# Fused transformer layer on one NeuronCore: first scores beside the last fills, waits on GpSimd, a last output in halves

## The chip, the cores and the metric

One NeuronCore of a Trainium2 chip runs the whole program in one launch. The metric is the device time of an execution in microseconds (us), as the median of several runs. Engines: TensorE (PE, matrix products and transposes, writes the eight PSUM banks), VectorE (DVE), ScalarE (ACT, activation functions, also issues DMAs), GpSimd (POOL), and SyncE (SP, issues DMAs). Each engine works through its own instruction list in order and waits on semaphores for the others.

## The reference

Four batches of 256 tokens with 128 features. `cond_8` mixes eight weight matrices per batch, then follow attention with 16 heads of 8 features, a mixture of two of eight experts plus a shared one, and a linear layer quantized per token. Cut to what matters:

```python
def layer(x, y):                                    # x (4, 256, 128), y = cond_8 (4, 8)
    w_b = einsum('bg,got->bot', y, weight * mask)   # conditioned weight of each batch
    h   = einsum('bnt,bot->bno', x, w_b) + bias
    Q, K, V = rope(heads(h @ Wq)), rope(heads(h @ Wk)), heads(h @ Wv)
    s   = where(causal, Q @ K.T / sqrt(8), -inf)    # 16 heads, 256 x 256
    x1  = x + (softmax(s) @ V) @ Wo
    y2  = sum over the top 2 experts of gate * mlp_e(x1) + mlp_shared(x1)   # gelu(x Wg) * (x Wu) @ Wd, inner 512
    q, scale = quantize_per_token(y2)               # amax / 127, round, clip
    wq, wscale = quantize_per_channel(L0_ffn_weight)
    return x1 + (q @ wq.T) * scale * wscale + L0_ffn_bias
```

## The kernel before

Everything stays on chip between loads and four stores. Batches run one after the other, but stages of neighbouring batches are woven together by hand: each engine has its own written-out order, and semaphores (`fill_read`, `nparts_ready`, `nm_stacked`, `parts_ready`, `mix_done` and so on) tie the orders together.

**Stages of a batch b.** `conditioned_weight` (GpSimd; batch 0 on VectorE) makes the weight. `condition(b)` (PE) and `hidden` (ScalarE) give `hT`. `projections(b)` gives Q and K in one bank and V in another; `rotary_cos` with `rotary_sin` or `rotary_swapped` (VectorE) rotate, `split` cuts the result into three bf16 parts (GpSimd in `split_ahead`, VectorE for batch 0), and DMAs stack the parts into `qst` and `kst`, 12 of 64 KB per batch. Then come the row maxima: PE makes 12 `fill`s per batch (scores of some heads, one PSUM bank each), VectorE reads each with `row_max`. `split_maxima` cuts the maxima into three bf16 parts by five small steps (`nparts`), PE transposes them (`maxima`), ScalarE copies them to `nmT` and issues the transfer that puts them as rows into `qst` (L457, `nm_stacked`), so that the product of the second pass already has the maximum subtracted. PE makes the 16 `score`s of that pass, ScalarE their exponentials (`softmax`, L463), PE the weighing with V in groups of four heads (`weigh`, L948), VectorE copies the group's sum (`raw`, L660), PE transposes it (`group_transpose`, L961), VectorE normalizes it. `project` and `attention_out` give x1 in two parts, `x_hi` (L679) and `x_lo` (L682). Then 12 expert `unit`s, with `gelu` on ScalarE and `product` on VectorE, are summed in one bank (MIX); `quantize`, `q_transposed` and `finish` give the output.

**Order around the change.** Batch 0 has two groups of maxima, of six fills each; the others have one. PE's order for batch 0 is: ten fills with `projections(1)` behind the second, `condition(2)`, `maxima(0, 0)`, the last two fills, `projections(2)`, then the loop `phase2`, in which scores 0 to 2 come first, `maxima(0, 1)` behind score 2, and score 8 waits for the second group's transfer. VectorE's order is: routing, six maxima and their split, rotation of batch 1, `expert_weights`, six maxima and their split, rotation of batch 2, `quantized_weight` (seven steps, L586 to L592), then the attention loop. GpSimd's order is: conditioned weights 1 and 2, `split_ahead(1)`, `weight_lo` of the shared expert, then per batch `expert_lo(b, 0)`, `weight_of(3)` for b = 0, `split_ahead(b + 2)`, `expert_lo(b, 1)`. SP issues the stacking, the loads of the experts (768 KB each, gated by `mix_done`) and the stores. From batch 1 on, units of batch b - 1 are interleaved with fills of batch b, and `quantize(b - 1)` runs beside the first scores of batch b.

What `keep_warm(n)` makes are products of ones into an idle bank, which nobody reads.

## Time and profile before

| | |
|---|---|
| median of three runs (181.23, 181.26, 184.42) | 181.26 us |
| profiled execution, its own time | 180.67 us |
| its span, first to last instruction | 178.9 us |
| busy share of the span: PE, DVE, ACT, POOL | 86%, 67%, 44%, 33% |
| mean granted TensorE clock | 0.984 |
| DMA | 13.33 MB, mean 75 GB/s |

The profile comes from one execution. The span leaves out what lies ahead of the first and behind the last instruction, 1.8 us here. A row of a timeline gives start, duration, engine, line, operation, the names of output and inputs, shapes, and how many instructions are merged (x2 and so on); in brackets stands the idle time ahead of it and what ended it. PEld is PE's weight load, ACTq and SPq are the queues on which these engines issue DMAs. A wait for several semaphores is put down to the one that came last.

### The profile page before, as it was taken

Reading aid. Unit: us, or ns where it says so; the run is one execution under the profiler, and the core shown is the slowest. Engines: PE = TensorE matmul, PEld = TensorE weight load, DVE = VectorE, ACT = ScalarE, POOL = GpSimd, SP = SyncE. Lnnn points to the kernel's source line nnn. Section 1 sums busy time; section 2 is a strip of 40 time slices with the busy share of each in tenths; the row PEclk is TensorE's granted clock in tenths of the full one; section 3 lists DMA queues with packets and bytes.
Section 4 is the critical chain, followed back from the end, with each engine's and each line's share of the span. In section 5 each row is a group of like instructions: output and inputs, shape, how many; then the busy total and the mean of one; then the engine's idle time right before and its main releaser. Section 6 shows DMA issues by size and latency. Waiting matters only on the chain.

```text
span 178.9 us, 3706 instructions
## 1 busy us (share of the span) xinstructions
PE 153.3 (86%) x1363; PEld 126.0 (70%) x1367; DVE 119.7 (67%) x306; ACT 79.0 (44%) x158; POOL 59.6 (33%) x51
## 2 busy tenths in 40 slices
PE   7897599718899999977999998999999799889941
PEld 7787488504565998945659987665898676679940
DVE  3878069999558993697689943769984276454363
ACT  1910543426470233864802248882233777523300
POOL 8343913999989000593220005004000500500000
PEclk9999999996999999999999999999999999999997
DMA  5803386231043033403300243010003600000001
GB/s 158 290 25 99 96 309 235 61 91 33 4 103 74 0 95 109 157 23 96 93 0 0 64 161 138 4 31 4 0 30 148 184 0 29 4 0 0 4 0 29
DMA packets 11153, 13.33 MB, mean 75 GB/s; under 512 B 1087, under 2 KB 9087, under 8 KB 11135
## 3 DMA queue, kind: packets, MB, share of 16 engines
q1 hardware_dynamic: 9248, 11.62, 20.9%
q10 hardware_dynamic: 1887, 1.48, 2.6%
q8 instruction: 11, 0.18, 0.4%
q14 instruction: 7, 0.06, 0.1%
HBM read 9.32 MB, written 0.52 MB: 55 GB/s over the span
## 4 chain that ended last, share of the span: by engine, by line
PE 56%; DVE 24%; DMA 11%; issue 4%; ACTq 2%; ACT 1%; SPq 0%; DVEq 0%
PE bank L841 16%; PE bank L877 11%; PE bank L948 6%; DVE nmax L639 6%; DMA qst<-nmT 5%; PE bank L930 4%; PE bank L901 4%; DMA xT_sb<-in_xT 4%; PE bank L931 3%; ACTq L287 2%; PE bank L898 2%; PE bank L961 2%; PE bank L805 2%; DMA kst<-parts 2%; DVE oT_raw L660 2%
## 5 line engine op out<-in xcount | busy, mean ns | idle before, releaser
L400 POOL TENSOR_TENSOR w_lo<-expert,w_hi 128x1024 fp32r<-128x1024 f32 x8 | 18.8, 2354 | 78.2 <-ACT w_hi L473 78.2
L448 ACT ACTIVATE gact<-bank 128x256 f32<-128x256 f32 x48 | 18.4, 383 | 48.5 <-PE bank L841 47.0
L639 DVE TENSOR_REDUCE nmax<-bank 128x2 f32<-128x512 f32 (+1 forms) x48 | 31.5, 682 | 6.2 <-PE bank L901 6.2
L463 ACT ACTIVATE probs<-bank 128x384 f32<-128x384 f32 x64 | 27.9, 494 | 14.7 <-PE bank L933 13.6
L841 PE MATMUL bank<-x_hi,w_hi 128*128 128x256 f32 x96 | 31.1, 326 | 1.8 <-ACT gact L448 1.1
L841 PE MATMUL bank<-x_lo,w_hi 128*128 128x256 f32 x96 | 26.6, 283 | 0.2
L841 PE MATMUL bank<-x_hi,w_lo 128*128 128x256 f32 x96 | 26.7, 280 | 0.0
L630 DVE SCALAR_TENSOR_TENSOR act_<-bank,gate_w,gact 128x256 f32<-128x256 f32 x32 | 15.4, 482 | 8.3 <-ACT gact L448 8.0
L841 PEld LDWEIGHTS bank<-x_hi,w_hi 128*128 128x128 f32 x96 | 18.1, 189 | 4.1 <-ACT gact L448 1.7
L930 PE MATMUL bank<-mask_sb,ident_bf 128*128 128x256 bf16 x64 | 18.1, 283 | 3.3 <-DMA qst<-nmT 1.6
L830 PE MATMUL bank<-ones 128*128 128x128 f32 x130 | 19.6, 302 | 1.0 <-POOL ones L386 1.0
L901 PE MATMUL bank<-kst,qst 128*128 128x256 bf16 (+1 forms) x128 | 18.2, 246 | 2.2 <-DMA kst<-parts 2.0
L877 PE MATMUL bank<-expert,act_ 128*128 128x128 f32 x128 | 19.4, 274 | 0.0
L830 PEld LDWEIGHTS bank<-ones 128*128 128x128 f32 x130 | 18.4, 216 | 1.3 <-POOL ones L386 1.0
L841 PEld LDWEIGHTS bank<-x_lo,w_hi 128*128 128x128 f32 x96 | 17.7, 188 | 1.0 <-DVE x_lo L682 1.0
L841 PEld LDWEIGHTS bank<-x_hi,w_lo 128*128 128x128 f32 x96 | 18.2, 189 | 0.0
L931 PE MATMUL bank<-qst,kst 128*128 128x256 bf16 x64 | 17.9, 280 | 0.0
L877 PEld LDWEIGHTS bank<-expert,act_ 128*128 128x128 f32 x128 | 16.9, 190 | 0.0
L898 PE MATMUL bank<-mask_sb,ident_bf 128*128 128x256 bf16 (+1 forms) x44 | 13.4, 305 | 1.7 <-DVE nmax L639 1.3
L633 DVE TENSOR_TENSOR act_<-bank,gact 128x256 f32<-128x256 f32 x16 | 6.8, 425 | 12.1 <-ACT gact L448 10.6
L948 PE MATMUL bank<-probs,val 128*32 128x256 f32 (+1 forms) x256 | 14.3, 344 | 0.0
L933 PE MATMUL bank<-qst,kst 128*128 128x128 bf16 x64 | 14.3, 224 | 0.0
(125 smaller groups left out, 253.2 us busy)
## 6 DMA issues: line engine op xcount, KB each, us to landing
expert<-in_experts SPq DMA_DIRECT2D x8, 768.0 KB, 4.4
qst<-parts SPq DMA_DIRECT2D x24, 64.0 KB
kst<-parts SPq DMA_DIRECT2D x18, 64.0 KB
shared_sb<-in_shared SPq DMA_DIRECT2D x1, 768.0 KB, 4.8
out<-res SPq DMA_DIRECT2D x4, 128.0 KB, 1.8
kst<-parts ACTq DMA_DIRECT2D x6, 64.0 KB
cw_sb<-in_cw ACTq DMA_DIRECT2D x1, 256.0 KB, 3.2
cw_sb<-in_cw SPq DMA_DIRECT2D x1, 256.0 KB, 3.6
```

The lines of the kernel that those rows point to most:

```text
L400: nc.gpsimd.tensor_tensor(w_lo[:, k], w[:, 0:2 * I], w_hi[:, k].bitcast(F32), ALU.subtract)\
L448: nc.scalar.activation(gact[:, u % 2], GATE[:, 0:S], ACT.Gelu_apprx_tanh).then_inc(gelu_ready, 1)
L463: nc.scalar.activation(probs[:, h % PSLOTS], ST_BANK[h % 3][:, 0:384], ACT.Exp, scale=ISQ).then_inc(exp_ready, 1)
L639: nc.vector.tensor_reduce(nmax[:, t, first:first + heads], S_BANK[f % 4][:].rearrange("p (h k) -> p h k", h=heads), AX.X, ALU.max, negate= ...
L830: pe.matmul(idle[:, 0:128], ones[:], ones[:], start=True, stop=True)
L841: return pe.matmul(dst[:, 0:S], w[:, k, col:col + 128], x[:], start=start, stop=stop)
L877: ins = pe.matmul(MIX[:, 128 * t:128 * t + 128], act_[:, u % 2, 128 * t:128 * t + 128], w[:, 2 * I + 128 * c:2 * I + 128 * c + 128], start ...
L898: pe.matmul(dst[:, :, 128 * t:128 * t + 128], ident_bf[:], mask_sb[:, 0, 0:heads, :], start=True, stop=False, skip_group_check=True)
L901: ins = pe.matmul(dst[:, i, :], qst[:, b, first + i, 128 * t:128 * t + 128], kst[:, b, first + i, 0:128 * (t + 1)], start=False, stop=(i = ...
L930: pe.matmul(diag, ident_bf[:], mask_sb[:, 1, 0:2, :], start=True, stop=False, skip_group_check=True)
L931: pe.matmul(dst[:, 0:S], kst[:, b, h, 0:128], qst[:, b, h, :], start=False, stop=False, skip_group_check=True)
L948: ins = pe.matmul(OT_BANK[j % 2][32 * i:32 * i + 32, cols], val[:, b, t, h, :], probs[:, h % PSLOTS, first:first + cols.stop - cols.start] ...
```

## The change

1. The first batch's scores use other banks (3, 2, 7 instead of 3, 0, 2), its second six fills only banks 1 and 0, its maxima are transposed through bank 6 instead of 7, the quantized weight's transpose goes to bank 1. PE issues scores 0 to 2 between the last fills; `projections(2)` move into the loop behind score 5, the second group of maxima behind score 7. On ScalarE the first maxima go ahead of `hidden(2)`, and `values(2)` with the second maxima behind the eighth exponential.
2. On VectorE the quantized weight moves ahead of the first maxima, batch 2's rotation behind the first normalization and `expert_weights` behind the second.
3. GpSimd waits for the quantized weight ahead of `weight_of(2)`, for the first parts of the maxima ahead of `split_ahead(1)`, for the second ahead of that split's last two steps, and for `quantize(b - 1)` ahead of `split_ahead(3)`. `split_ahead(2)` goes behind `expert_lo(0, 1)`.
4. SP issues the second expert's load of a batch only when the maxima have been stacked.
5. The first load of x covers one batch instead of two, the late one three; the last layer's weight is loaded on ScalarE's queue.
6. The last output is made and stored in two halves of 128 tokens (`last_output`), the second by ScalarE's queue.

```diff
+        FIRST_ST_BANK = (bank[3], bank[2], bank[7])
-        WQT, WSCALE = bank_bf[7][:, 0:D], bank[7][:, D:2 * D]
+        WQT, WSCALE = bank_bf[1][:, 0:D], bank[1][:, D:2 * D]
+        LAST_QT, LAST_FFN = (bank_bf[7], bank_bf[3]), (bank[0], bank[2])
-            return bank_bf[7] if b == 0 else bank_bf[3]
+            return bank_bf[6] if b == 0 else bank_bf[3]
+        def fill_bank(b, f):
+            return S_BANK[f % 2] if b == 0 and f >= FILLS // 2 else S_BANK[f % 4]
...
-            for h in range(0 if b == 0 else 3, H + PV_LAG + 2):
+            for h in range(3, H + PV_LAG + 2):
-                if b == 0 and h == 2:
+                if b == 0 and h == 5:
+                    yield "projections", AHEAD
+                if b == 0 and h == HALF - 1:
                     yield "maxima", 1
...
-                                   ("x", xT_sb[:, 0:2 * S], xT[:, 0:2 * S]), ("aw", aw[:], attn_w),
+                                   ("x", xT_sb[:, 0:S], xT[:, 0:S]), ("aw", aw[:], attn_w),
...
                 at_least(sp, mix_done, UNITS * (b - 1) + C * (k + 1) if b else 0)
+                if b > 0 and k == 1:
+                    sp.wait_ge(nm_stacked, 16 * (group_number(b, 0) + 1))
...
-            sp.dma_start(fw_sb[:], fw).then_inc(ld["fw"], 16)
-            store(B - 1)
-            sp.wait_ge(stored, 16 * B)
+            sp.wait_ge(res_ready, B)
+            sp.dma_start(out[B - 1][:, 0], res[:, 0]).then_inc(stored, 16)
+            sp.wait_ge(stored, 16 * (B + 1))
...
             eng.wait_ge(parts_ready, 3 * b + 2)
+            if b == 1:
+                eng.wait_ge(nparts_ready, 2)
...
             weight_of(1)
+            pool.wait_ge(wqbf_ready, 1)
             weight_of(2)
+            pool.wait_ge(nparts_ready, 1)
             split_ahead(1)
...
                 if b == 0:
                     weight_of(3)
-                if b + AHEAD < B:
+                    expert_lo(0, 1)
+                    split_ahead(AHEAD)
+                elif b + AHEAD < B:
+                    pool.wait_ge(q_ready, b)
                     split_ahead(b + AHEAD)
-                expert_lo(b, 1)
+                if b > 0:
+                    expert_lo(b, 1)
...
-            nc.scalar.dma_start(xT_sb[:, 2 * S:B * S], xT[:, 2 * S:B * S]).then_inc(x_late, 16)
+            nc.scalar.dma_start(xT_sb[:, S:B * S], xT[:, S:B * S]).then_inc(x_late, 16)
+            nc.scalar.dma_start(fw_sb[:], fw).then_inc(ld["fw"], 16)
...
+                if b == 0:
+                    maxima(0, 0)
+                    expert_hi(0, 0)
                 ahead = b + AHEAD < B
                 if ahead:
                     hidden(b + AHEAD)
...
                     softmax(b, h)
-                    if b == 0 and h == 0:
+                    if b == 0 and h == HALF - 1:
+                        values(AHEAD)
                         maxima(0, 1)
                 expert_hi(b, 1)
             for u in range(UNITS):
                 gelu(B - 1, u)
+            act.wait_ge(res_ready, B + 1)
+            nc.scalar.dma_start(out[B - 1][:, 1], res[:, 1]).then_inc(stored, 16)
...
+            def interleaved(ops):
+                n[0] += 1
+                ops(0).then_inc(dve_step, 1)
+                n[0] += 1
+                ops(1).then_inc(dve_step, 1)
+            def last_output():
...
+                for ops in (reduce, step, inverse, scaled, rounded):
+                    interleaved(ops)
+                for t in range(QT):
+                    dve.wait_ge(dve_step, n[0] - 1 + t)
+                    nc.vector.tensor_scalar(q_bf[:, t], q_tok[:, 1, t], -ROUND, None, ALU.add).then_inc(q_ready, 1)
+                for t in range(QT):
+                    dve.wait_ge(qtr_done, B + t)
+                    nc.vector.tensor_copy(q_T[:, 128 * t:128 * t + 128], LAST_QT[t][:, 0:128]).then_inc(qT_ready, 1)
+                for t in range(QT):
+                    dve.wait_ge(ffn_done, B + t)
+                    link(nc.vector.scalar_tensor_tensor(fin[:, t], LAST_FFN[t][:, 0:D], qstat[:, 1, t:t + 1],
+                                                        wscale[:], ALU.mult, ALU.mult))
+                    nc.vector.tensor_tensor(res[:, t], fin[:, t], fin2[:, t], ALU.add).then_inc(res_ready, 1)
...
             routing()
+            quantized_weight()
...
-                    expert_weights()
-                if b == 0:
-                    quantized_weight()
...
                         normalize(b, i)
+                        if b == 0 and i == 0:
+                            rotary_cos(AHEAD)
+                            rotary_sin(AHEAD)
+                        if b == 0 and i == 1:
+                            expert_weights()
...
+                if b == 1 and f == 0:
+                    pe.wait_ge(wqT_ready, 1)
+                if b == 0 and f >= FILLS // 2:
+                    pe.wait_ge(fill_read, f - 1)
...
-            keep_warm(22)
+            keep_warm(20)
             condition(1)
-            keep_warm(4)
-            for f in range(FILLS - 2):
+            keep_warm(6)
+            for f in range(FILLS // 2 + 2):
                 fill(0, f)
-                if f == 1:
+                if f == 3:
                     projections(1)
...
                 if b == 0:
-                    for f in range(FILLS - 2, FILLS):
-                        fill(0, f)
+                    fill(0, 8)
+                    condition(AHEAD)
+                    fill(0, 9)
+                    score(0, 0)
+                    score(0, 1)
+                    fill(0, 10)
+                    score(0, 2)
+                    fill(0, 11)
```

## Rows read from the trace of the kernel before

**Rows 1.** The page, part 4: chain that ended last, shares by engine.

```profile
PE 56%; DVE 24%; DMA 11%; issue 4%; ACTq 2%; ACT 1%; SPq 0%; DVEq 0%
```

**Rows 2.** Timeline of VectorE, 20 to 57 us: start, duration, line, operation, [idle before].

```profile
21.95 1.29 DVE L639 TENSOR_REDUCE nmax<-bank 128x4 f32<-128x512 f32 x2 [4.47 <-PE bank L901]
...
28.09 0.17 DVE L654 TENSOR_TENSOR nrest<-nrest,nparts 128x16 f32<-128x16 f32 x1
...
29.98 1.14 DVE L580 TENSOR_TENSOR gate_w<-gexp,ginv 128x8 f32<-128x8 f32 x1
...
35.86 2.19 DVE L654 TENSOR_TENSOR nrest<-nrest,nparts 128x16 f32<-128x16 f32 x1
...
38.91 1.39 DVE L611 TENSOR_TENSOR roped<-bank,rope_sb 64x512 f32<-64x512 f32 x2
...
41.04 1.50 DVE L589 TENSOR_SCALAR wdiag<-ident,wstat 128x128 f32<-128x128 f32 x1
...
55.61 0.42 DVE L679 TENSOR_TENSOR x_hi<-bank,xT_sb 128x256 fp32r<-128x256 f32 x1 [0.19 <-PE bank L982]
...
56.40 0.42 DVE L682 TENSOR_TENSOR x_lo<-x1T,x_hi 128x256 fp32r<-128x256 f32 x1
```

**Rows 3.** Timeline of GpSimd, 35 to 52 us.

```profile
35.67 2.35 POOL L400 TENSOR_TENSOR w_lo<-shared_sb,w_hi 128x1024 fp32r<-128x1024 f32 x1
...
45.75 1.27 POOL L365 TENSOR_TENSOR roped<-roped 128x512 f32<-128x512 f32 x1
...
50.90 0.61 POOL L374 CAST parts<-rest 128x512 bf16<-128x512 f32 x1
```

**Rows 4.** Busy time by stretch: stretch, its length, busy us, granted clock, DMA share, GB/s.

```profile
40.00:41.00 1.00, 0.63 (x4) 0.51 (x5) 0.90 (x4) 1.00 (x3) 0.92 (x2) 0.50 0.42 108
```

**Rows 5.** Timeline of TensorE, 33 to 48 us.

```profile
33.18 1.10 PE L805 MATMUL bank<-hT,aw 128*128 128x256 f32 x4 [0.18 <-DVE nmax L639]
...
34.98 0.27 PE L930 MATMUL bank<-mask_sb,ident_bf 128*128 128x256 bf16 x1 [0.25 <-DVE nmax L639]
...
42.08 1.48 PE L948 MATMUL bank<-probs,val 128*32 128x256 f32 x16
...
46.52 0.86 PE L948 MATMUL bank<-probs,val 128*32 128x256 f32 x16
...
47.93 0.44 PE L961 MATMUL bank<-ident,oT_raw 128*128 128x128 f32 x2
```

**Rows 6.** Timeline of ScalarE, 20 to 40 us: the two issues of batch 0's maxima.

```profile
31.51 0.80 ACTq L457 DMA_DIRECT2D qst<-nmT  x1
...
39.04 0.73 ACTq L457 DMA_DIRECT2D qst<-nmT  x1
```

**Rows 7.** The page, part 6: DMA issues, count, KB each, median us to landing.

```profile
out<-res SPq DMA_DIRECT2D x4, 128.0 KB, 1.8
```

**Rows 8.** The chain in order of time, batch 3's maxima: start, us, what.

```profile
137.57 5.06 DMA qst<-nmT
```

**Rows 9.** Timeline of ScalarE: exponentials of batch 2, then the first of batch 3.

```profile
111.25 2.40 ACT L463 ACTIVATE probs<-bank 128x384 f32<-128x384 f32 x6 [0.28 <-PE bank L933]
...
143.16 0.49 ACT L463 ACTIVATE probs<-bank 128x384 f32<-128x384 f32 x1 [0.59 <-PE bank L933]
```

**Rows 10.** Timeline of VectorE: the same scaling in quantize(0) and quantize(1).

```profile
77.71 1.73 DVE L696 TENSOR_SCALAR q_tok<-y_tok,qstat 128x128 f32<-128x128 f32 x2
...
112.29 0.61 DVE L696 TENSOR_SCALAR q_tok<-y_tok,qstat 128x128 f32<-128x128 f32 x2
```

**Rows 11.** Timeline of TensorE: the transposes of batch 0's quantized tokens.

```profile
81.47 0.28 PE L991 MATMUL bank<-ident_bf,q_bf 128*128 128x128 bf16 x2 [2.15 <-DVE q_bf L699]
```

**Rows 12.** Timeline of ScalarE, the start: batch 0's hidden activation.

```profile
9.03 0.47 ACT L434 ACTIVATE hT<-bank,cbias_sb 128x256 f32<-128x256 f32 x1 [0.40 <-PE bank L795]
```

**Rows 13.** Timeline of VectorE, the last output: its first and last instruction.

```profile
172.20 0.42 DVE L692 TENSOR_REDUCE qstat<-bank 128x2 f32<-128x256 f32 x1 [0.80 <-PE bank L877]
...
176.18 0.42 DVE L718 TENSOR_TENSOR res<-fin 128x256 f32<-128x256 f32 x1
```

## The prediction and its working

> **What bounds the kernel now.** I read the page's chain first, then the chain in order of time, then each engine's timeline around the steps that the diff touches. The chain is TensorE (PE) for 56% and VectorE (DVE) for 24% [rows 1], but that mean hides two kinds of stretch. Where expert units run, PE is the limit and the diff changes nothing. Between the first fills and batch 0's first expert unit DVE is the limit, and there the diff does most of its work.
>
> The reader should look at DVE up to 57 us [rows 2]. Two instructions are far too long for their shapes: the second `nrest` step (L654, 16 elements per partition) takes 2.19 us, and `wdiag` (L589, 128 elements) 1.50. The first ends at 38.05, and GpSimd's 2.35 us subtraction at 38.02 [rows 3]: a DVE instruction with two operands in SBUF, or a scaling from SBUF to SBUF, stands still until the GpSimd instruction beside it ends. In the other group of maxima the same step took 0.17 [rows 2]. `gate_w` (L580, 1.14) is a third victim. On DVE's queue behind `nrest` stand batch 2's rotation (three instructions of 0.69, two are shown) and the seven steps of the quantized weight, and only then the first copy of `oT_raw`, which PE needs. PE starves meanwhile: its granted clock is 0.50 (1.2 GHz) from 40 to 41 [rows 4], and the first weighing costs 1.48 instead of 0.86 [rows 5].
>
> **Batch 0, step by step.** *First half.* The second projection now follows fill 3, so four maxima are read ahead of it and two behind it; their parts are ready at 28.4 as they are now [rows 2]. No gain taken.
>
> *What leaves DVE's queue.* `expert_weights` leaves the place ahead of the second six maxima: 1.14 and two small steps like the 0.17, so 1.5 us [rows 2]. The quantized weight moves into the 4.47 us in which DVE waits for the first fill [rows 2]; seven steps of at most 0.3 (the undisturbed scaling in [rows 10]) make 2.1 us, hidden by that gap. If the cover were gone they would cost those 2.1. GpSimd waits meanwhile (`wqbf_ready`); behind that wait stands `weight_of(2)`, some two us later, which nobody asks for before `condition(2)` near 30. The two `nparts_ready` waits keep GpSimd out of both chains of maxima, so L654 goes back to 0.17: 2.0 us. Batch 1's last parts come about 1 us later, needed at 47.
>
> *The first hop.* From the end of the `nrest` chain to the issue of the nmT transfer it takes 0.9 (38.05 to 39.04, less the cast) [rows 2, 6], so the first issue comes at 29.3. How long does the transfer take? Bounds: 1.8 for a small store [rows 7] and 5.06 for the same transfer while an expert's 768 KB move [rows 8]. I take 2.3, nearer the small one in size, and the expert loads of batch 0 have nearly drained by then. Score 0 runs at 31.6 while fills 10 and 11 are open in banks 0 and 1. That is the overlap. The last maxima end near 34 and the second parts are ready at 35 instead of 38.2.
>
> *The second hop* is the price. Scores 0 to 7 come first: eight exponentials of 0.40 [rows 9], `projections(2)` between scores 5 and 6 (1.10 and a shorter pair, 1.4) [rows 5], one weighing (0.8) and 0.5 of start. The eighth exponential ends at 31.6 + 5.9 = 37.5. ScalarE then does `values(2)` and the copy (0.4 each, no more than an exponential) and issues; with 2.3 for the hop, score 8 comes at 40.6, with PE empty for some 3.5 us. Before, this hop was covered by scores 3 to 7.
>
> *The rotation lands elsewhere.* After the score (0.3) and the first transpose (0.45) DVE normalizes (0.55), does batch 2's rotation (2.1 [rows 2]) and only then copies the second `oT_raw` (0.4); with 0.2 of hand-overs the second transpose runs at 40.6 + 4.0 = 44.6, against 47.93 [rows 5]. From there to `x_hi` the old trace needs 7.7 [rows 2, 5]. `expert_weights` and the copies of the quantized weight now sit on DVE in that stretch, beside GpSimd's fourth conditioned weight, and batch 1's first fill waits for the copies: I take 0.4, between 0 and 2 (one held instruction). `x_hi` at 52.7 instead of 55.61: **2.9 gained**.
>
> *What moves into its place.* `split_ahead(2)` on GpSimd now stands behind `expert_lo(0, 1)`, so its six instructions run from about 51.5 to 57 instead of 45.75 to 51.5 [rows 3]: beside `x_lo` (L682, both operands in SBUF, 0.42 now [rows 2]), on which the first unit waits. Bounds 0 and one GpSimd instruction, 1.27 [rows 3]; **0.4 lost**. SP's stacking of batch 2 moves with it and ends some 2 us ahead of batch 1's first expert load.
>
> **Batch 1.** `quantize(0)` is the same collision: its pair of `q_tok` scalings takes 1.73, that of the next pass, with GpSimd idle, 0.61 [rows 10]. PE waits 2.15 for `q_bf` [rows 11]. With GpSimd behind `q_ready` the chain ends ahead of that transpose: **2.1 gained**. Behind this wait stands `split_ahead(3)`, 2.5 us later, whose stacking nobody needs for another 25. But it now runs beside the addition into `res` (two SBUF operands) in the attention loop: bounds 0 and 1.27, **0.3 lost**.
>
> The Trainium skill (SBUF — State Buffer, section Who interferes with whom) says that the port pair shared by these engines is held for a whole instruction, and that a VectorE instruction with two SBUF inputs collides with a GpSimd instruction that reads SBUF. The row of L654, which ends 0.03 us after GpSimd's subtraction, agrees. Taken strictly the rule speaks against this change too, since the moved splits read SBUF in every step: that is rival 2.
>
> **Batches 2 and 3.** The second expert load is issued together with the nmT transfer, which takes 4.55 and 5.06 (two such, the longer is shown [rows 8]). With `load_expert(b, 1)` behind `nm_stacked` it should take 2.3, and the first score is held by nothing. The first exponential then starts when its table is loaded, so what counts is ScalarE's idle time: 0.28 behind the first exponential in both, and 0.59 ahead of it in batch 3 [rows 9]. **0.3 and 0.9 gained.** The load comes 2 us later for a use ten us on; behind the wait on SP stand `stack(3)` and the stores, none urgent. In batch 1 the first score sits behind projections and the table load: nothing.
>
> **Start and end.** One more DMA issue on ScalarE (at most 0.73 [rows 6]) stands ahead of its slot fills, which were done 0.40 before `hT` could start [rows 12]. That margin is what an earlier landing of the halved `xT` could have gained; the issue uses it up: **0.05 lost**, between 0 and 0.33. The last output takes 4.4 us from the first reduction (172.20) to the end of the last addition (176.60) [rows 13]. In halves, the second half's links hide behind the first's and `fin2` is done before the last sum, but each half adds a fixed cost and the last issue goes by ScalarE: **0.4 gained**, between 0 and 1.
>
> **Sum.** -2.9 + 0.4 - 2.1 + 0.3 - 0.3 - 0.9 + 0.05 - 0.4 = -5.9 (rounded). The profiled execution took 180.67 us: 174.8. The median of the runs shown, 181.26, is 0.6 above it, so I forecast **175.4**, 3.2% less.
>
> **Rivals.** (1) *The hop stays long.* Two hops in series stand open on PE in batch 0. At 5.06 each they add 5.5, and batches 2 and 3 gain nothing (1.2): 182. At 3.5 each: 177.8. For it: the first is issued when batch 0's expert loads are just draining. Against: before, score 0 at 34.98 was released by a maximum and not by its transfer [rows 5], issued at 31.51 [rows 6], so that one took under 3.5. Chance 0.12, around 178.
>
> (2) *The lock only moves.* `x_lo` and `res` wait for a whole GpSimd instruction each (0.9 beyond my terms) and `expert_weights` for two (0.8): 178.0 at worst, 177 likely. For it: L654 and L589 show just that. Against: by my times these places fall on GpSimd's short instructions or their ends. Chance 0.17.
>
> (3) *It doesn't do what it says.* Scores beside fills bring nothing because the second hop and the rotation set the end, and `x_hi` stays at 55.6: 178.3. For it: PE's 3.5 us without work are as long as the stall removed. Chance 0.10.
>
> (4) *The other sign: PE's clock.* PE had been almost without work before the 0.50 of [rows 4]; the new empty stretch ahead of score 8 may bring it again. For 3 us that costs 1 to 1.5 of PE work, which hides behind the rotation. If the clock stayed at 1.2 GHz through the 10 us of attention that follow, PE's work there would nearly double (1.48 against 0.86 [rows 5]): +8 to +10, 183 to 185. It decides once the low clock takes over 6 us of PE's work more than now. Against: the weighing at 46.52 ran at full speed again [rows 5] under no heavier load. Chance 0.05.
>
> My own forecast, 173 to 177, has 0.56.
>
> **How the numbers follow.** The low ends (nothing held, hops of 1.8, 1 us at the end) give 173.0, rival 2's worst and slower hops up to 178.6; that leaves out rival 4 and the worst of rival 1. About 2% can be told from no change here: 177.6. Below it lie my forecast and most of rival 2 (0.56 + 0.15) and a third of rivals 1 and 3 (0.07): faster 0.78. The rest of these is within 2%: 0.17. Slower by over 2%: 0.05.
>
> **What would show it.** Both L654 rows of batch 0 at 0.2 and `wdiag` at 0.2 to 0.3 near 18; score 0 near 31.6 with fill 10 behind it; score 8 near 40.6; `x_hi` at 52.7; no wait of PE for `q_bf`; nmT hops of 2 to 3 us in batches 2 and 3. Wrong if score 8 comes after 42, if L682 or the addition into `res` lasts over 1 us, or if the granted clock is below 1 past 46.

## The result and the profile after

The changed kernel takes **172.67 us** (median of 4 executions, 171.46 to 175.15) beside 181.95 of the kernel before on the same chip: ratio 0.948, 95% interval 0.9389 to 0.9572, **5.2% faster**. Forecast were 175.4 us and a range whose low end is 173.0. Now and then an execution of either kernel is some 2 to 4 us longer as a whole; the ratios leave these out, and the median of e7 in the table below holds two of them. The profiled execution took 171.46 us, 1.2 less than the median; so the changed kernel was run and profiled once more (e13 below): 172.73 us (172.36 to 173.01), ratio 0.9485 (0.9412 to 0.9557), profiled at 172.36.

The page, part 4, the chain that ended last. Against [rows 1] TensorE rose from 56% to 69%, VectorE fell from 24% to 13%, and the transfers fell from 11% to 3%.

```profile
PE 69%; DVE 13%; ACTq 5%; ACT 5%; DMA 3%; issue 3%; DVEq 0%
```

The timeline of VectorE, whose columns are those of [rows 2]:

```profile
25.70 1.29 DVE L665 TENSOR_REDUCE nmax<-bank 128x2 f32<-128x512 f32 x2 [1.33 <-PE bank L990]
...
27.66 0.18 DVE L680 TENSOR_TENSOR nrest<-nrest,nparts 128x16 f32<-128x16 f32 x1
...
34.02 0.17 DVE L680 TENSOR_TENSOR nrest<-nrest,nparts 128x16 f32<-128x16 f32 x1
...
41.35 1.39 DVE L637 TENSOR_TENSOR roped<-bank,rope_sb 64x512 f32<-64x512 f32 x2
42.77 0.43 DVE L686 COPY oT_raw<-bank 128x256 f32<-128x256 f32 x1
...
51.34 0.42 DVE L705 TENSOR_TENSOR x_hi<-bank,xT_sb 128x256 fp32r<-128x256 f32 x1 [0.20 <-PE bank L1071]
...
52.13 0.42 DVE L708 TENSOR_TENSOR x_lo<-x1T,x_hi 128x256 fp32r<-128x256 f32 x1
...
73.14 0.61 DVE L721 TENSOR_SCALAR q_tok<-y_tok,qstat 128x128 f32<-128x128 f32 x2
...
78.14 0.54 DVE L743 TENSOR_TENSOR res<-fin 128x256 f32<-128x256 f32 x1
...
163.58 0.49 DVE L764 TENSOR_REDUCE qstat<-bank 128x1 f32<-128x128 f32 x2 [0.20 <-PE bank L962]
...
167.29 0.29 DVE L799 TENSOR_TENSOR res<-fin 128x128 f32<-128x128 f32 x1
```

Both `nrest` steps take 0.17 or 0.18 where one took 2.19 [rows 2]; the scaling in `quantize(0)` takes 0.61 where it took 1.73 [rows 10]; `x_lo` stays at 0.42. GpSimd, below, has the waits in brackets that the change gave it (the first, second and fourth row; the third, without one, comes up again with e13):

```profile
19.34 1.90 POOL L365 TENSOR_TENSOR wtmp<-cw_sb,y_sb 128x1024 f32<-128x1024 f32 x1 [1.54 <-DVE wq_bf L618]
...
34.54 1.16 POOL L388 TENSOR_TENSOR rest<-rest,parts 128x512 f32<-128x512 f32 x1 [1.28 <-DVE nparts L681]
...
52.26 1.31 POOL L383 TENSOR_TENSOR rest<-roped,parts 128x512 f32<-128x512 f32 x1
...
74.54 1.27 POOL L378 TENSOR_TENSOR roped<-roped 128x512 f32<-128x512 f32 x1 [2.74 <-DVE q_bf L724]
```

TensorE's timeline has score 0 (30.99), fill 10 behind it (31.54), score 8 behind the second hop (39.50), the first weighing behind that, the second transpose (43.26, in [rows 5] 47.93), and the transposes of `q_bf` with no wait where [rows 11] had 2.15:

```profile
30.99 0.27 PE L1019 MATMUL bank<-mask_sb,ident_bf 128*128 128x256 bf16 x1
...
31.54 0.27 PE L987 MATMUL bank<-mask_sb,ident_bf 128*128 128x256 bf16 x1
...
39.50 0.28 PE L1019 MATMUL bank<-mask_sb,ident_bf 128*128 128x256 bf16 x1 [3.03 <-DMA qst<-nmT]
...
40.65 1.51 PE L1037 MATMUL bank<-probs,val 128*32 128x256 f32 x16
...
43.26 0.69 PE L1050 MATMUL bank<-ident,oT_raw 128*128 128x128 f32 x2
...
74.86 0.28 PE L1080 MATMUL bank<-ident_bf,q_bf 128*128 128x128 bf16 x2
```

ScalarE issues the two hops of batch 0 (the transfers `qst<-nmT` of its two groups of maxima) at 28.82 and 37.33 ([rows 6]: 31.51 and 39.04), and seven exponentials of batch 2 now run back to back where [rows 9] had a gap:

```profile
28.82 0.80 ACTq L478 DMA_DIRECT2D qst<-nmT  x1
...
37.33 0.73 ACTq L478 DMA_DIRECT2D qst<-nmT  x1
...
103.30 2.76 ACT L484 ACTIVATE probs<-bank 128x384 f32<-128x384 f32 x7
```

One table carries what follows. It has, from the profile of each kernel, the start of `x_hi` of batch 0, the stretches from one batch's `x_hi` to the next, and the tail from the last `x_hi` to the end of the span; ahead of them the median time. The experiments ran on four chips, on which the median of the kernel before lay between 181.4 and 182.9, so a difference of under 1 us between medians of two chips says nothing by itself.

| kernel | us | x_hi of batch 0 | to batch 1 | to batch 2 | to batch 3 | tail |
|---|---|---|---|---|---|---|
| before | 181.26 | 55.61 | 36.20 | 32.21 | 32.23 | 22.65 |
| after | 172.67 | 51.34 | 33.53 | 31.56 | 31.17 | 22.00 |
| e13 after, again | 172.73 | 52.38 | 33.53 | 31.56 | 31.14 | 21.99 |
| e1 no parts waits | 172.65 | 52.32 | 33.53 | 31.59 | 31.15 | 22.01 |
| e2 no q wait | 175.75 | 52.09 | 36.94 | 31.56 | 31.16 | 22.05 |
| e3 no load gate | 174.26 | 52.11 | 34.50 | 32.11 | 32.02 | 22.06 |
| e4 scores behind fills | 172.99 | 53.12 | 33.53 | 31.54 | 31.16 | 21.95 |
| e5 before, waits alone | 176.85 | 54.51 | 34.36 | 31.56 | 31.16 | 22.71 |
| e6 projections early | 172.94 | 52.78 | 33.53 | 31.59 | 31.14 | 21.96 |
| e7 undivided output | 173.81 | 51.36 | 33.53 | 31.56 | 31.16 | 22.89 |
| e8 rotation early | 172.81 | 52.17 | 34.25 | 31.59 | 31.12 | 21.97 |
| e9 hidden layer first | 172.92 | 52.06 | 34.38 | 31.57 | 31.14 | 22.05 |
| e10 second maxima early | 171.28 | 51.13 | 34.22 | 31.57 | 31.14 | 22.04 |
| e11 idle products | 172.04 | 51.19 | 34.56 | 31.57 | 31.14 | 21.94 |
| e12 x_lo free | 173.09 | 51.74 | 33.82 | 31.56 | 31.14 | 21.94 |
| e14 e8 and e11 | 171.33 | 50.59 | 34.22 | 31.59 | 31.13 | 21.97 |
| e15 e8, e10, e12 | 170.81 | 50.66 | 33.65 | 31.59 | 31.13 | 21.97 |
| e16 e15, weights later | 168.97 | 48.77 | 33.53 | 31.56 | 31.13 | 22.11 |
| e17 fills first | 176.78 | 56.58 | 33.55 | 31.56 | 31.15 | 21.96 |

Where an experiment leaves them alone, the two stretches behind batch 1 repeat within 0.05 us and the tail within 0.2. Batch 0 of the same kernel moves by 1.0 (51.34 and 52.38). So effects behind batch 0 can be read off the table, and those in batch 0 need rows of their own.

### The profile page after: what moved, and what is told of

It reads as the page before. It is cut to its first block, busy times and chain, and to the rows that moved or that the text cites. A ratio compares the mean times of both kernels' runs of the same rounds, so it can differ in the third digit from the quotient of the medians.

```text
span 169.6 us, 3692 instructions
## 1 busy us (share of the span) xinstructions
PE 150.8 (89%) x1349; PEld 124.9 (74%) x1353; DVE 111.7 (66%) x313; ACT 78.3 (46%) x158; POOL 59.9 (35%) x51
## 3 DMA queue, kind: packets, MB, share of 16 engines
q10 hardware_dynamic: 2175, 1.74, 3.3%
## 4 chain that ended last, share of the span: by engine, by line
PE 69%; DVE 13%; ACTq 5%; ACT 5%; DMA 3%; issue 3%; DVEq 0%
PE bank L926 19%; PE bank L962 12%; PE bank L1037 8%; PE bank L1019 6%; PE bank L990 5%; PE bank L1020 4%; DVE nmax L665 4%; PE bank L987 3%; ACTq L298 3%; PE bank L889 2%; PE bank L1050 2%; PE bank L1022 2%; DMA kst<-parts 2%; PE bank L1071 1%; DVE oT_raw L686 1%
## 5 line engine op out<-in xcount | busy, mean ns | idle before, releaser
L915 PE MATMUL bank<-ones 128*128 128x128 f32 x116 | 17.7, 308 | 1.0 <-POOL ones L401 1.0
L915 PEld LDWEIGHTS bank<-ones 128*128 128x128 f32 x116 | 16.7, 223 | 1.2 <-POOL ones L401 1.0
```

The costliest lines, as they stand in the source:

```text
L915: pe.matmul(idle[:, 0:128], ones[:], ones[:], start=True, stop=True)
```

## The experiments

### Which waits carry it (e1, e2, e3, e5)

e1 takes GpSimd's waits for the quantized weight and for the maxima's parts out of the changed kernel.

```diff
             weight_of(1)
-            pool.wait_ge(wqbf_ready, 1)
             weight_of(2)
-            pool.wait_ge(nparts_ready, 1)
             split_ahead(1)
...
-            if b == 1:
-                eng.wait_ge(nparts_ready, 2)
```

> The changed kernel without three of GpSimd's new waits: the one on the quantized weight ahead of weight_of(2), and the two on the parts of the maxima (nparts_ready 1 and 2) around and in split_ahead(1). All else stays, the order of VectorE's and TensorE's work too. Theory A (most of the gain in batch 0 is VectorE's steps no longer held beside GpSimd's): the steps of the first or of the second split_maxima, 0.17 to 0.2 us each now, show one or two rows of over 1 us again, x_hi of batch 0 goes from 51.34 to 53.0 or later, and the time is 1.5 to 3 us above the changed kernel's. Rival B (the gain comes from the order of work, the scores beside the fills above all): a step or two is held, but x_hi of batch 0 stays within 0.7 us of 51.34, and so does the time.

Measured: 172.65 us, ratio 0.9516 (0.9464 to 0.9569), the changed kernel's time. The hold (a VectorE step that stands still beside a GpSimd instruction) is back all the same. From e1's timeline of VectorE, of GpSimd and of TensorE:

```profile
33.20 1.14 DVE L673 CAST nparts<-nmax 128x16 bf16<-128x16 f32 x1
...
35.30 2.21 DVE L677 CAST nparts<-nrest 128x16 bf16<-128x16 f32 x1
```

```profile
33.15 1.16 POOL L386 TENSOR_TENSOR rest<-rest,parts 128x512 f32<-128x512 f32 x1
...
35.10 2.37 POOL L413 TENSOR_TENSOR w_lo<-shared_sb,w_hi 128x1024 fp32r<-128x1024 f32 x1
```

```profile
37.56 0.28 PE L996 MATMUL bank<-ident_bf,nparts 128*24 128x128 bf16 x2 [1.49 <-DVE nparts L677]
```

Each held step starts inside a GpSimd instruction and ends with it (34.34 and 34.31; 37.51 and 37.47). Together they lose 3.0 us. TensorE's transposes of these parts, though, come only 1.37 later than in the changed kernel (37.56 against 36.19), since there the parts, ready at 34.4, had waited 1.8 us for their turn in TensorE's queue. Score 8 comes 0.9 later (40.42 against 39.50), and `x_hi` at 52.32 lies between the 51.34 and 52.38 of the changed kernel's own two profiles. Theory A was right on the steps and wrong on the time: these three waits are worth under 1 us.

e2 takes away GpSimd's wait for `q_bf`, e3 SP's gate ahead of the second expert's load:

```diff
                 elif b + AHEAD < B:
-                    pool.wait_ge(q_ready, b)
                     split_ahead(b + AHEAD)
```

```diff
-                if b > 0 and k == 1:
-                    sp.wait_ge(nm_stacked, 16 * (group_number(b, 0) + 1))
```

> The changed kernel without GpSimd's wait on q_ready ahead of split_ahead(3). Theory A: split_ahead(3) starts some microseconds before 74.5 and runs beside quantize of batch 0; one of the chain's steps takes over 1 us again, TensorE waits for q_bf as in the kernel before (2.15 us there), x_hi of batch 1 is 1 to 2.2 us later and so is the time. Rival: that stall went because GpSimd's work was reordered ahead of it (split_ahead(2) earlier, expert_lo moved), the chain stays undisturbed without the wait, and the time is within 0.4 us of the changed kernel's.

> The changed kernel without SP's wait that holds the load of a batch's second expert back until that batch's first maxima are stacked. Theory (the gate shortens the hops of batches 2 and 3): the DMA from nmT to qst takes 5 to 6 us again in batches 2 and 3, ScalarE or TensorE waits there for 0.3 to 0.6 us as before, and the time is 0.7 to 1.2 us above the changed kernel's. Rival (the hop got its room in batches 2 and 3 by other means, or lies hidden): within 0.3 us.

e2: 175.75 us (ratio 0.9682, 0.9633 to 0.9731), 3.1 above the changed kernel. The chain is held again in four of its steps, most of all in these two:

```profile
74.93 1.73 DVE L720 TENSOR_SCALAR q_tok<-y_tok,qstat 128x128 f32<-128x128 f32 x2
...
77.43 1.20 DVE L723 TENSOR_SCALAR q_bf<-q_tok 128x256 bf16<-128x256 f32 x1
```

The stretch to batch 1 is 36.94 against 33.53. Of these 3.41 us, 0.78 belong to `x_lo` (1.20 us there in place of 0.42; see e13). The wait is worth the other **2.63**. The chain itself, from `y_tok` to the end of `q_bf`, takes 5.28 us where it took 2.58 in the changed kernel, and VectorE's copy of the first raw group stands behind it.

e3: 174.26 us (0.959, 0.9543 to 0.9638), 1.6 above. In its chain in order of time the hops of batches 2 and 3 are long again:

```profile
100.19 4.46 DMA qst<-nmT
...
132.28 4.84 DMA qst<-nmT
```

TensorE waits for them ahead of score 0, here in e3 and then in the kernel before; in the changed kernel it does not:

```profile
104.69 0.28 PE L1017 MATMUL bank<-mask_sb,ident_bf 128*128 128x256 bf16 x1 [0.47 <-DMA qst<-nmT]
...
137.16 0.28 PE L1017 MATMUL bank<-mask_sb,ident_bf 128*128 128x256 bf16 x1 [0.81 <-DMA qst<-nmT]
```

```profile
109.99 0.28 PE L930 MATMUL bank<-mask_sb,ident_bf 128*128 128x256 bf16 x1 [0.55 <-DMA qst<-nmT]
...
142.67 0.28 PE L930 MATMUL bank<-mask_sb,ident_bf 128*128 128x256 bf16 x1 [1.03 <-DMA qst<-nmT]
```

In the changed kernel SP's wait for the same two hops ends 2.3 us behind their issue (98.42 to 100.7 and 130.01 to 132.3).

The stretches grow by 0.55 and 0.85 (32.11 and 32.02 against 31.56 and 31.17): the gate is worth **1.40**. Batch 1's 0.97 there is `x_lo` (1.39 us), not the gate.

e5 puts waits alone into the kernel before, in its own order of work. (The wait for the first parts of the maxima is not among them, and the one for the quantized weight stands ahead of `weight_of(3)`.)

```diff
             eng.wait_ge(parts_ready, 3 * b + 2)
+            if b == 1:
+                eng.wait_ge(nparts_ready, 2)
...
                 if b == 0:
+                    pool.wait_ge(wqbf_ready, 1)
                     weight_of(3)
+                else:
+                    at_least(pool, q_ready, b if b + AHEAD < B else 0)
...
+                if b > 0 and k == 1:
+                    sp.wait_ge(nm_stacked, 16 * (group_number(b, 0) + 1))
```

> The kernel before with the change's waits alone, in its own order of work: GpSimd waits for the quantized weight ahead of weight_of(3), for the second parts of the maxima inside split_ahead(1), and for q_bf ahead of split_ahead(3); SP holds the second expert's load of batches 1 to 3 back for the first stacked maxima. Theory A (collisions are most of the gain): q_bf's 2.15 us wait in batch 1 goes, one of the held steps of the second split_maxima too, and the time falls by 3 us or more from that of before, to 178 or below. Rival B (overlap and order are most of it): the waits alone give 1 to 2.5 us in batch 1 and nothing in batch 0, since GpSimd then only comes later, into other steps; the time is 179 or above, and could even rise where weight_of(3) waits for the quantized weight, which this kernel makes late.

Measured: 176.85 us, ratio 0.9713 (0.9635 to 0.9791). The stretches to batches 2 and 3 are those of the changed kernel (31.56 and 31.16), and to batch 1 it is 34.36, with `x_lo` at 1.25 in it. So from batch 0's `x_hi` to batch 3's the waits are the whole gain. In batch 0 they bring 1.10, of which 0.5 is a start that came earlier in that run (`hT` at 8.53 against 9.03); the rival's sentence holds there, GpSimd's products now hold the quantized weight's steps (1.74 and 2.39). The other 2 to 3 us of batch 0 need the new order. Within that order, the other banks, the earlier quantized weight and the later `expert_weights` were not taken out one by one.

### Which part of the order carries batch 0 (e17, e9, e4, e6)

e17 puts fills 8 and 9 with the third hidden layer ahead of the first maxima on TensorE; e9 puts the hidden layer alone ahead, on ScalarE too.

```diff
-                if b < B:
-                    maxima(b, 0)
                 if b == 0:
                     fill(0, 8)
                     condition(AHEAD)
                     fill(0, 9)
+                if b < B:
+                    maxima(b, 0)
+                if b == 0:
                     score(0, 0)
```

```diff
-                if b == 0:
-                    maxima(0, 0)
-                    expert_hi(0, 0)
                 ahead = b + AHEAD < B
                 if ahead:
                     hidden(b + AHEAD)
+                if b == 0:
+                    maxima(0, 0)
+                    expert_hi(0, 0)
...
```

> The changed kernel with the first maxima on TensorE behind fill 8, condition(2) and fill 9, as in the kernel before, in place of ahead of them; ScalarE's order stays. Theory (the maxima had been held by fills that wait for VectorE to read their banks: fill 8 starts at 29.89 behind a wait of 1.51 us): the copy to nmT goes from 28.41 to about 31.2, score 0 from 30.99 to about 33.8, x_hi of batch 0 comes 1.5 to 3 us later, and the time is 174.2 to 175.7. Rival (the second group's hop, not the first's, sets x_hi; the first has slack as the second split had in e1): under 1 us.

> The changed kernel with the first maxima behind the third hidden layer again: on TensorE condition(2) stands ahead of maxima(0, 0) and of fills 8 and 9, on ScalarE hidden(2) ahead of maxima(0, 0) and expert_hi(0, 0). In the changed kernel the copy to nmT starts 1.38 us behind the first step of split_maxima (28.41 against 27.03), in the kernel before 3.65 us behind it. Theory (the maxima's place in the queues is the largest part of batch 0's gain): the copy goes to 29.0 to 30.5, score 0 from 30.99 to 31.7 to 33, and the time rises by 0.7 to 2 us. Rival (condition(2) alone costs TensorE 0.4 us; what held the maxima in the kernel before was the rest of that queue): under 0.7 us.

e17: 176.78 us (ratio 0.97, 0.9631 to 0.9768), **4.1** above the changed kernel and more than expected. `x_hi` of batch 0 (56.58) is later than in the kernel before. TensorE:

```profile
30.89 0.28 PE L1000 MATMUL bank<-ident_bf,nparts 128*24 128x128 bf16 x2
33.79 0.39 PE L1019 MATMUL bank<-mask_sb,ident_bf 128*128 128x256 bf16 x1 [2.62 <-DMA qst<-nmT]
...
36.01 0.42 PE L987 MATMUL bank<-mask_sb,ident_bf 128*128 128x256 bf16 x1
```

The maxima now stand behind fill 8, which waits for VectorE to read a bank, so score 0 goes from 30.99 to 33.79. And fills 10 and 11, behind two and three scores, go from 31.54 and 32.14 to 34.83 and 36.01, and VectorE waits 4.03 us for the first of them. Part of the 4.1 is TensorE's clock: the granted clock is 0.50 from about 32.3 to 39 and again from 46 to 49.4, with waits of 2.62 and 2.87 us in TensorE's rows there, where the first profile of the changed kernel has one such stretch of 3.4 us. With the maxima late, nothing of batch 0's gain is left, although the scores stand at their new place.

e9: 172.92 us (0.9463, 0.9416 to 0.951). The copy of nmT starts 1.88 behind the first step of `split_maxima` (28.70 and 26.82), against 1.38 in the changed kernel: the hidden layer is worth 0.5 in this row, and the median shows 0.2. The rival held: the fills (e17), not the hidden layer, had held the maxima.

e4 issues scores 0 to 2 behind fills 10 and 11; e6 puts `projections(1)` behind fill 1 again.

```diff
                     fill(0, 9)
+                    fill(0, 10)
+                    fill(0, 11)
                     score(0, 0)
                     score(0, 1)
-                    fill(0, 10)
                     score(0, 2)
-                    fill(0, 11)
```

```diff
-                if f == 3:
+                if f == 1:
                     projections(1)
```

> The changed kernel with scores 0, 1 and 2 of batch 0 issued behind fills 10 and 11, not between them; their banks stay apart. Theory B (running beside the last fills is what brings the first exponentials forward): score 0 goes from 30.99 to 31.5 or 31.7, the eighth exponential ends at 37.3 to 37.5 in place of 36.78, and the time is 0.5 to 0.7 us above the changed kernel's. Theory A (the place of the scores among the fills matters little beside the collisions; the earlier fill 11 gives back to the second maxima what the scores lose): within 0.3 us.

> The changed kernel with projections(1) behind fill 1 again in place of fill 3. The prediction had taken nothing for this move; the trace has the first parts of the maxima 0.5 us earlier than it said (27.9 against 28.4). Theory: the projections' time on TensorE stands ahead of fills 2 to 5 again, the sixth row maximum ends some 0.4 to 0.5 us later than at 27.0, and the time rises by 0.3 to 0.5 us. Rival: VectorE's row maxima, which run back to back at 1.29 us each, are the bound there, and the time stays within 0.2 us.

e4: 172.99 us (0.9523, 0.9472 to 0.9573). Score 0 starts at 32.10, 1.1 later, since fills 10 and 11 go ahead and fill 11 waits 0.26 for VectorE, and score 8 at 40.36, 0.9 later. `x_hi` is 0.7 behind that of e13, whose half clock lasted as long. The medians differ by 0.3, which these intervals can't tell from nothing. e6: 172.94 us (0.9529, 0.9427 to 0.9631). The first step of `split_maxima` comes at 27.41, where the fifteen other profiles with its `hT` (9.01 or 9.02) and the moved projections have 26.81 to 27.30: a few tenths at most, as small as the run's own scatter. Not settled.

### What the run decides, and what bounds batch 0 then (e13, e12, e8, e10, e11, e14)

e13 is the changed kernel, unaltered; e12 lets `split_ahead(2)` wait for `x_lo`.

```diff
                     expert_lo(0, 1)
+                    pool.wait_ge(x1_lo_ready, 1)
                     split_ahead(AHEAD)
```

> The changed kernel once more, unaltered, as the measure of what repeats. Theory (the run decides about 1 us in batch 0 and 0.8 us in batch 1): x_hi of batch 0 lies between 51.3 and 52.2, the half clock lasts 3 to 4 us, and the stretch from x_hi to x_hi of batch 1 is 33.5 or 34.2 to 34.6, by whether x_lo meets a step of GpSimd; the stages behind repeat within 0.05 us, at 31.56, 31.17 and 22.0. Rival (the kernel repeats and the experiments moved these): x_hi at 51.3 and x_lo at 0.42 again.

> The changed kernel with one more wait on GpSimd: split_ahead(2) starts only behind x_lo of batch 0. The stretch from x_hi of batch 0 to x_hi of batch 1 was 33.53 us in the changed kernel and in three experiments, and 34.25 to 34.50 in those where x_hi came near 52.1, where x_lo took 1.0 us longer. Theory (x_lo is held by a step of split_ahead(2) whenever the two meet, and the run decides whether they do): the stretch is 33.5 us or less whatever the place of x_hi, and x_lo takes 0.42 us. Rival (the later split_ahead(2) meets other steps of VectorE, or delays the fourth batch's stack): the stretch is 34 us or more.

e13 has `x_lo` at 0.42 again, but goes fully by neither of its two expectations: `x_hi` came at 52.38 (the theory had 51.3 to 52.2) with a half clock of 6.8 us (3 to 4). VectorE and GpSimd in e13, and then in e11, where it is held:

```profile
53.17 0.42 DVE L708 TENSOR_TENSOR x_lo<-x1T,x_hi 128x256 fp32r<-128x256 f32 x1
```

```profile
53.33 1.27 POOL L383 TENSOR_TENSOR rest<-roped,parts 128x512 f32<-128x512 f32 x1
```

```profile
51.98 1.41 DVE L708 TENSOR_TENSOR x_lo<-x1T,x_hi 128x256 fp32r<-128x256 f32 x1
```

```profile
51.96 1.15 POOL L383 TENSOR_TENSOR rest<-roped,parts 128x512 f32<-128x512 f32 x1
```

The one that starts second pays: `x_lo` 0.16 ahead costs GpSimd 0.1 (1.27 against 1.16 in e11), 0.02 behind costs `x_lo` 1.0. In the changed kernel it was 0.13 ahead (52.13 and 52.26). Of the fifteen profiles of the changed kernel and its variants, e5 among them, without e12's wait, eight have it held (1.08 to 1.41 us; in e5 by another product of GpSimd), all with a stretch of 34.22 us or more; wherever in them, or with e12's wait, `x_lo` takes 0.42, the stretch is 33.82 or less. The Trainium skill (SBUF — State Buffer, section Who interferes with whom) says that issue order decides which of the two engines blocks. These four rows agree on who pays; but in e13 GpSimd lost 0.1 of the 0.26 us that the two overlap. e12: 173.09 us (0.9515, 0.9447 to 0.9583), stretch 33.82, `x_lo` 0.42. The theory held on `x_lo`; the stretch is 0.3 above the 33.5 expected, for a reason that no row here shows, and the time shows no gain, as batch 0's scatter is larger.

Another scatter is TensorE's clock. From the busy times by stretch (columns as in [rows 4]) of the changed kernel, of e13 and of e11, which puts 12 idle products behind the second maxima:

```profile
36.00:40.00 4.00, 0.97 (x10) 0.61 (x9) 0.37 (x1) 1.03 (x4) 3.84 (x3) 1.00 0.34 83
40.00:41.00 1.00, 1.00 (x12) 0.65 (x13) 0.76 (x4) 0.99 (x3) 1.00 (x1) 0.80 0.39 97
41.00:44.00 3.00, 3.00 (x26) 1.77 (x19) 2.16 (x5) 1.34 (x3) 2.84 (x3) 0.50 0.08 20
44.00:46.00 2.00, 2.00 (x28) 1.32 (x29) 1.86 (x9) 0.90 (x2) 1.76 (x4) 1.00 0.02 4
```

```profile
41.00:44.00 3.00, 3.00 (x26) 1.55 (x25) 2.52 (x6) 1.23 (x3) 2.84 (x3) 0.50 0.06 17
44.00:46.00 2.00, 2.00 (x17) 1.59 (x19) 1.16 (x8) 0.95 (x3) 1.76 (x4) 0.62 0.00 0
```

```profile
41.00:44.00 3.00, 1.91 (x28) 1.34 (x21) 2.41 (x5) 1.28 (x4) 2.84 (x3) 1.00 0.09 23
```

In the one run the granted clock falls to 0.50 (1.2 GHz) shortly behind the 3 us in which TensorE waits for the second hop, and is back at 44; in the other it falls within that wait, near 38.7, and is back near 45.5, for the same kernel. With the idle products it stays at 1.00 (2.4 GHz). The clock is not all of the scatter: in e2, whose edit lies behind batch 0, the half clock is as short as in the first profile, but the maxima start 0.2 later, the second hop takes 2.4 us, score 8 comes at 39.98 and `x_hi` at 52.09.

The first diff below is that of e11. e8 moves batch 2's rotation ahead of the first normalization, into VectorE's idle 36.4 to 40.2; e10 moves the second maxima one score earlier; e14 is e8 and e11 together.

```diff
                     elif what == "maxima":
                         maxima(b, i)
+                        keep_warm(12, bank[0])
```

```diff
                         raw(b, i)
+                        if b == 0 and i == 0:
+                            rotary_cos(AHEAD)
+                            rotary_sin(AHEAD)
...
                         normalize(b, i)
-                        if b == 0 and i == 0:
-                            rotary_cos(AHEAD)
-                            rotary_sin(AHEAD)
```

```diff
-                if b == 0 and h == HALF - 1:
+                if b == 0 and h == HALF - 2:
                     yield "maxima", 1
...
+                    if b == 0 and h == HALF - 3:
+                        maxima(0, 1)
                     if b == 0 and h == HALF - 1:
                         values(AHEAD)
-                        maxima(0, 1)
```

> The changed kernel with VectorE's rotation of batch 2 (0.68 and 1.39 us at 40.66 and 41.35) moved ahead of the normalization of group 0, into the stretch from 36.4 to 40.2 in which VectorE waits for the second scores. Theory (once scores are no longer late, VectorE's order sets when the second group's raw products are done): raw of the second group comes up to 2 us earlier than 42.77, the later transposes follow, and x_hi of batch 0 is 0.5 to 2 us earlier, and the time as much. Rival (TensorE's weighted sums at half clock bound that stretch, VectorE's rotation lies beside them): within 0.3 us.

> The changed kernel with 12 idle products (0.23 us each by the rows at the start, 2.8 us in all) on TensorE in the stretch in which it waits for the second group's nmT, from 36.5 to 39.5. They compute nothing that is used. Theory (the granted clock of 0.50 from 40 to 44 is the price of that idle stretch): no second between 40 and 46 has a granted clock under 0.95, the first weighed group takes 0.86 us in place of 1.51, the second and third transposes 0.4 in place of 0.69, x_hi of batch 0 comes 1 to 1.5 us earlier, and the time falls by about as much. Rival (VectorE's steps bound that stretch, raw and rotation): the clock stays full and the time is within 0.4 us.

> The idle products of e11 and the moved rotation of e8 together. Theory (at half clock TensorE's weighted sums bound the second group, at full clock VectorE's rotation ahead of its raw copy does): the second oT_raw goes from 42.83 to 41.6, TensorE's wait of 1.09 us for it goes, and x_hi of batch 0 is 0.8 to 1.3 us ahead of e11's 51.19. Rival: the next wait of TensorE (0.92 us for wscale, or the exponentials) takes its place, and x_hi is within 0.4 us of e11's.

> The changed kernel with the second maxima one step earlier: on TensorE behind score 6 in place of score 7 and values(2), on ScalarE behind the sixth exponential, with values(2) where it was. In the changed kernel the parts of those maxima are ready at 34.4 and are transposed at 36.19. Theory (the hop of the second group lies on the path, and its start was set by the queues): score 8 starts at 37.6 to 38.6 in place of 39.50, x_hi of batch 0 comes 0.5 to 1.9 us earlier, and the time falls by as much. Rival (what bounds there is the half clock of TensorE behind its idle stretch, 1.5 us for 16 products against 0.86; a shorter idle stretch only moves it): within 0.4 us.

e8 alone: 172.81 us (0.9461, 0.9373 to 0.9548), nothing. Its second `oT_raw` comes at 43.26 behind 2.00 us of waiting for TensorE, which weighs at half clock. e11 alone: 172.04 us (0.9424, 0.9382 to 0.9465). The clock is full, but the second `oT_raw` stays at 42.83, and now TensorE waits for VectorE:

```profile
43.31 0.44 PE L1050 MATMUL bank<-ident,oT_raw 128*128 128x128 f32 x2 [1.09 <-DVE oT_raw L686]
```

Each bound hides the other. Both taken away, in e14: 171.33 us (0.94, 0.9308 to 0.9492), the second `oT_raw` at 41.60, with score 8 at 39.52 as in e11 (39.55), and `x_hi` at 50.59, and the next wait shows up on TensorE, with its cause on VectorE, `gate_w` beside GpSimd's fourth conditioned weight:

```profile
45.45 0.38 PE L990 MATMUL bank<-kst,qst 128*128 128x128 bf16 x4 [0.89 <-DVE wscale L623]
```

```profile
43.52 1.11 DVE L606 TENSOR_TENSOR gate_w<-gexp,ginv 128x8 f32<-128x8 f32 x1
```

e10: 171.28 us (0.9378, 0.9341 to 0.9415). Score 8 starts at 38.62, TensorE's wait is 1.71 in place of 3.03, and the clock stays at 1.00 with no idle product at all. A shorter wait did what filling it did.

### The tail, and a faster kernel (e7, e15, e16)

e7 has the last output undivided: `quantize` with one transpose stage, one product, one addition and one store.

```diff
...
-                    if b < B:
-                        quantize(b - 1)
+                    quantize(b - 1)
                 if b == B:
-                    last_output()
+                    q_transposed(b - 1)
+                    finish(b - 1)
...
```

> The changed kernel with the last output undivided: quantize, one transpose stage, one product and one store as in the kernel before. The prediction took 0.4 us for the two halves; the tail's stage was 0.65 us shorter than before. Theory: the time rises by 0.4 to 0.65 us. Rival (the second half's own store, issued by ScalarE, only shifts the end, and the stage is shorter for another reason): within 0.2 us.

The tail is 22.89 against 22.00: the halves are worth **0.89** in this kernel, more than expected. The kernel before had 22.65, so something else in the change lengthens the tail by 0.24; what, no run shows.

e15 joins e8, e10 and e12; e16 also moves the experts' weights one group later:

```diff
-                        if b == 0 and i == 1:
+                        if b == 0 and i == 2:
                             expert_weights()
```

> The earlier second maxima of e10, the moved rotation of e8 and the free x_lo of e12 together. Theory (they lie at different places and add up): x_hi of batch 0 at 49.8 to 50.4, 33.5 to 33.8 us from there to that of batch 1, and a time of 170.0 to 170.8, below the changed kernel's 172.67 and e10's 171.28. Rival (the next wait, TensorE's for wscale, takes most of it back): 170.8 to 171.5.

> The kernel of e15 with the weights of the experts on VectorE one group later, behind the third group's normalization in place of the second's, so that the copies of the quantized weight and its scales, for which TensorE waited 0.92 us in e10, come ahead of them. Theory: that wait is gone, and the time is 0.3 to 0.9 us below that of e15. Rival (the fills of batch 1 behind that wait are not on the path, and the weights only move their own hold): within 0.2 us of e15.

e15: 170.81 us (0.9302, 0.9211 to 0.9394), at the edge between theory and rival, and `x_hi` at 50.66 misses the theory's bounds: the wait for `wscale`, 2.51 us on TensorE here, took back a part, as the rival said. Its cause is the same hold as before: `expert_weights` now falls on GpSimd's fourth conditioned weight, and a step of four elements per partition stands still for a whole product.

```profile
41.46 1.89 DVE L606 TENSOR_TENSOR gsum<-gexp 128x4 f32<-128x4 f32 x1
```

```profile
41.44 1.90 POOL L365 TENSOR_TENSOR wtmp<-cw_sb,y_sb 128x1024 f32<-128x1024 f32 x1
```

e16 moves these steps behind that product (`gsum` 0.54, `gate_w` 0.57 in place of 1.89 and 1.11): **168.97 us** (168.75 to 169.29; 0.9278, 0.9206 to 0.9349), on the same chip as e13's 172.73, so 2.2% below the changed kernel. Its median is 1.8 below e15's and its `x_hi` 1.89, twice the gain that was expected; but e15's five runs reach from 169.44 to 172.55 and the two intervals overlap, so it is the rows that show the gain and not the medians. The third `oT_raw` comes at 42.68 (45.08 in e15), and `x_hi` of batch 0 is at 48.77, 6.84 ahead of the kernel before:

```profile
42.68 0.43 DVE L688 COPY oT_raw<-bank 128x256 f32<-128x256 f32 x1 [0.84 <-PE bank L1039]
...
48.77 0.42 DVE L707 TENSOR_TENSOR x_hi<-bank,xT_sb 128x256 fp32r<-128x256 f32 x1 [0.19 <-PE bank L1073]
```

## Why the prediction was too slow

The direction was as forecast, and most of the rows that were to show it came: the held steps went (`wdiag` at 18.07 took 0.29), score 0 ran beside the fills, the wait for `q_bf` went, the hops of batches 2 and 3 took 2.3 us. None of the prediction's own signs of being wrong is in the changed kernel's two profiles. What failed is the price of the steps, and in batch 0 also what the gain was put down to. The sum: -5.9 us, where the repeated run shows 180.67 - 172.36 = -8.3 and the first profile -9.2. Term by term, against the table:

- **Batch 0, "2.9 gained".** It gained 3.23 (e13) to 4.27. Two of its steps were off. *"No gain taken"* for the first half: the parts were ready at 28.0 (27.8 in e13) and not 28.4. And the second hop's chain was taken too long: its eighth exponential ended at 36.78 (forecast 37.5), its hop took 2.2 us of the 2.3 allowed (37.33 to 39.50), and the second transpose ran at 43.26 (44.6). In e13, whose score 8 came 0.1 earlier, the longer half clock put the second transpose at 44.03 and `x_hi` 1.0 later. The 2.0 us named for L654 are no term of the sum, which goes by times, but they are where the prediction looked for the gain, and e1 shows 3.0 us of held steps costing 0.9 at score 8. What the gain cannot do without is the first maxima ahead of the fills that wait for VectorE: without that step, in e17, all of it is gone, 4.1 us of the time with the clock's part in it.
- **"0.4 lost" on `x_lo`.** A mean over a race that goes one way or the other by 0.1 to 0.2 us: 0 in both runs of the changed kernel, 0.7 to 1.0 where it is lost. Rival 2 had the place and the size right for `x_lo`, whose condition is now known, and the place for `expert_weights`, where e14 and e15 show it; not for `res`.
- **Batch 1, "2.1 gained" and "0.3 lost".** The step that failed is taking TensorE's wait as the whole price. e2 prices it at 2.63: the held chain also made TensorE's next transposes late, since VectorE copies the raw groups behind that chain, which was 2.7 us longer as a whole. The addition into `res` took 0.54 in place of 0.42 and nobody waited for it. Together this stretch gave 2.67 where 1.4 was forecast, and it is the largest miss, 1.27.
- **Batches 2 and 3, "0.3 and 0.9".** Measured 0.65 and 1.06 (1.09 in e13). The step "what counts is ScalarE's idle time" failed: TensorE had waited 0.55 and 1.03 for these hops ahead of score 0, which is nearly the gain, and behind that score stand the last products of the batch before (in e3 it waits 0.47 and 0.81).
- **Start and end.** `hT` starts at 9.02 as before, so 0 and not 0.05 lost (the longer issue in [rows 6] is 0.80, not the 0.73 written there). The tail gave 0.65 where 0.4 was forecast.

On e13 the misses add up to 0.33 + 1.27 + 0.35 + 0.19 + 0.31 = 2.45, which is 174.8 - 172.36 up to rounding. The offset to the median was taken as 0.6 and was 0.37 in e13. The range missed by 0.3. Its low end put every held step at nothing but left most gains at their forecast size, though those of `q_bf` and the gate had been read from one engine's wait alone. It was also added up too high: the low ends that it names (0.4, 0.4 and 0.3 of held steps, 0.5 for each hop of batch 0, 0.6 at the end) lead from 175.4 to 172.7 and not to 173.0.

Rival 1 fell (a second hop of 2.2 us in batch 0, 2.3 in batches 2 and 3). Rival 3 fell too, as `x_hi` did not stay at 55.6; but on the scores it was nearly right, since e4 finds their place among the fills worth 0.7 us of `x_hi` and nothing clear of noise in the time, and the 4.1 us of e17 belong to the place of the maxima. Rival 4's clock came, at the place named, and stayed for 3.4 to 6.8 us, not the 10 that it needed. That it "hides behind the rotation" was right for the short one, as e8, e11 and e14 show, and not for e13's, which cost 1.0.

## What to carry to other kernels

A short chain of small VectorE steps that other engines wait for should have GpSimd's long instructions held back by a semaphore; here such waits cost no time that a run shows, and alone, the gate on a load among them, they were worth 2.9% (e5). It pays where the path runs through the chain: 2.63 us at `q_bf`, under 1 us at the maxima of batch 0, whose parts waited in TensorE's queue anyway. The price of a stall is not the one wait that it ends in: price it by the stretch from one fixed landmark to the next, and expect what stands behind it in the same queue to be late too. Where removing one bound brings nothing, look which engine waits now and remove both together: e8 brought nothing alone, and on top of e11 it brought 1.2 us at the second `oT_raw` and 0.6 at `x_hi`.

## What the runs showed that was not expected

- Two instructions of 0.42 and 1.16 us that meet decide by a lead of 0.02 to 0.16 us which of them stands still, and it cost the path 0.7 to 1.0 us or nothing (e11 and e13 at the ends). One profile can't tell a kernel that is free of such a meeting from one that happened to win it.
- The clock of the same kernel was 0.50 for 3.4 us in one run and for 6.8 in the next (summed from the granted clock by microsecond), with 3.03 and 3.17 us of waiting ahead of score 8. e4 and e6 had the long one too, behind 3.01 and 3.04, the other variants with one such wait the short one, behind 2.57 to 3.32. What sets the length was not settled. Waiting 1.71 us (e10) or filling the gap (e11) left it at 1.00.
- A hop of 24 KB that takes 2.3 us with the gate took 4.5 and 4.8 beside an expert's load (e3). The Trainium skill (DMA: Bandwidth & Descriptors, section Issuing engines are not separate DMA queues) says that transfers issued by ScalarE and SyncE run on the same engines and interleave; these rows agree, as the two were issued by different engines.
